# Batch 1's tanh and head copies at later experts, products ahead of routing steps, GpSimd's residual sums behind the heads' conversion

## The edit

Four things move in the engines' lists, and nothing is added or left out. On ScalarE batch 1's tanh goes from ahead of step 7's gelus to ahead of step 8's, and the four copies of the heads' high part from ahead of step 7's to ahead of step 11's. On VectorE the down-products of a step come ahead of its routing steps, the routing steps are spread to step 12 instead of 11, and the five parts of the exponential go with routing steps 5 to 9 instead of 3 to 7. On GpSimd both residual sums come behind the heads' conversion (`heads`); before, the sum of batch 0 stood ahead of batch 1's root, and both ahead of the conversion.

```diff
-SPREAD_A = 7
+SPREAD_A = 11
 WT_A, WT_B = 4, 13
-TANH = (None, 7)
-ROUTE_B = (6, 6, 6, 7, 7, 7, 8, 8, 9, 9, 10, 10, 10, 11)
+TANH = (None, 8)
+ROUTE_B = (6, 6, 6, 7, 7, 8, 8, 9, 9, 10, 10, 11, 11, 12)
...
@@ vector_program
                 if n == SPREAD_B[1]:
                     ve.wait_ge(g_hl, 1)
                     spread(1, 1)
-                for i, at in enumerate(ROUTE_B):
-                    if n == at:
-                        route(1, i)
-                        if 3 <= i < 8:
-                            exponential(1, i - 3)
                 if n == WT_B:
                     weights(1)
                 for d in downs_at(n):
                     down(d)
+                for i, at in enumerate(ROUTE_B):
+                    if n == at:
+                        route(1, i)
+                        if 5 <= i < 10:
+                            exponential(1, i - 5)
...
@@ pool_program
             for b in range(B):
                 norm_root(1, b)
+            heads()
+            for b in range(B):
                 residual(b)
-            heads()
```

## What the kernel has to compute

```python
h = x @ Wm + bm                        # x: layernorm of the residual stream
t = h.reshape(bs * L_ * H, HD)         # HD = 32
w = softmax(t @ expert_emb)            # 16 experts
topw, topi = top_k(w, 2)
hmid = gelu(einsum('td,edi->tei', t, W1) + b1)
eo = einsum('tei,eio->teo', hmid, W2) + b2
comb = (take_along_axis(eo, topi) * topw).sum(axis=1)
x = x + tanh(g_ffn[0]) * (comb.reshape(bs, L_, d) @ Wo + bo)
```

## Where the time went without the edit

| | us |
|---|---|
| median of 2 timed runs (161.18 and 168.26) | 164.72 |
| the profiled execution | 154.28 |
| its span on the slowest core (core 7) | 152.4 |
| TensorE busy in that span | 140.1 |
| ScalarE busy | 96.2 |
| VectorE busy | 95.8 |
| GpSimd busy | 52.3 |

### Its profile

One profiled execution on the slowest core, in us unless ns is written; L12 is line 12 of the kernel. 1 busy time (PEld: TensorE's weight loads), 2 busy tenths in 40 slices (PEclk: granted clock), 3 DMA queues, 4 the chain that ended last, 5 costly groups with the idle time before them and its releaser, 6 DMA issues.

```text
span 152.4 us, 2401 instructions; the slowest of 8 cores (148.8 to 152.4 us)
## 1 busy us (share of the span) xinstructions
PE 140.1 (92%) x860; PEld 69.9 (46%) x860; DVE 95.8 (63%) x202; ACT 96.2 (63%) x124; POOL 52.3 (34%) x46
## 2 busy tenths in 40 slices
PE   6999999999999999857999179999999999999992
PEld 1358586468888887621474012223222234222351
DVE  4009996996535557899937997897453334533372
ACT  3733488330022827799947995557779988799920
POOL 3001210004301018002304003688897366466650
PEclk9999999999999999998579965999999999999999
DMA  3999710008970000000007953375189633460001
GB/s 84 213 274 247 285 52 6 0 0 264 261 211 4 2 0 0 0 0 0 0 34 198 219 138 110 82 207 148 52 215 241 161 109 134 134 178 0 0 4 69
DMA packets 6546, 16.52 MB, mean 108 GB/s; under 512 B 1505, under 2 KB 2913, under 8 KB 6306
## 3 DMA queue, kind: packets, MB, share of 16 engines
q1 hardware_dynamic: 6534, 16.37, 39.2%
HBM read 15.58 MB, written 0.79 MB: 107 GB/s over the span
## 4 chain that ended last, share of the span: by engine, by line
PE 77%; DVE 8%; ACT 7%; POOL 4%; issue 2%; POOLq 0%; DVEq 0%
PE PS L353 17%; PE PS L337 16%; PE PS L582 5%; PE PS L571 5%; POOL W L1205 4%; PE PS L402 3%; PE PS L508 3%; ACT SPEC L1029 3%; PE PS L488 3%; DVE TS L734 3%; PE PS L426 3%; PE PS L594 2%; PE PS L372 2%; PE PS L392 2%; PE PS L542 2%; PE PS L302 2%
## 5 line engine op out<-in xcount | busy, mean ns | idle before, releaser
L1029 ACT ACTIVATE SPEC<-PS 128x1024 f32<-128x1024 f32 x40 | 38.8, 1031 | 7.5 <-PE PS L337 7.1
L337 PE MATMUL PS<-TS,EW 98*128 98x512 f16 x124 | 36.0, 411 | 6.9 <-ACT X L1029 3.6
L1205 POOL TENSOR_TENSOR W<-W,XA 128x512 f32<-128x512 f32 x18 | 23.4, 1298 | 18.7 <-DVE XA L829 17.6
L337 PEld LDWEIGHTS PS<-TS,EW 98*128 98x128 f16 x124 | 9.8, 101 | 39.3 <-ACT SPEC L1029 15.9
L353 PE MATMUL PS<-SPEC,E 128*32 128x512 f32 x152 | 21.3, 651 | 0.0
L1160 POOL TENSOR_TENSOR SM<-SM 128x2 f32<-128x2 f32 (+1 forms) x6 | 5.3, 876 | 40.2 <-DVE SM L667 24.6
L1205 POOL TENSOR_TENSOR W<-W,XT 128x512 f32<-128x512 f32 x10 | 12.8, 1285 | 9.0 <-DVE XT L829 8.4
L829 DVE SCALAR_TENSOR_TENSOR XA<-PS,CV,HW 128x512 f32<-128x512 f32 x10 | 7.4, 748 | 6.4 <-PE PS L353 5.0
L829 DVE SCALAR_TENSOR_TENSOR XA<-PS,CV,S 128x512 f32<-128x512 f32 x9 | 6.8, 751 | 7.1 <-PE PS L353 6.3
L1043 ACT ACTIVATE XT<-PS,CV 128x256 f32<-128x256 f32 x4 | 2.0, 564 | 11.8 <-PE PS L372 11.8
L1029 ACT ACTIVATE EWF<-PS 128x1024 f32<-128x1024 f32 x6 | 6.1, 1022 | 3.3 <-PE PS L337 3.3
(11 more groups left out here) (176 smaller groups left out, 253.8 us busy)
## 6 DMA issues: line engine op xcount, KB each, us to landing
S<-wtd SPq DMA_DIRECT2D x32, 128.0 KB, 2.9
HW<-wtd SPq DMA_DIRECT2D x32, 128.0 KB, 3.2
W<-in_w SPq DMA_DIRECT2D x2, 512.0 KB, 10.3
W<-in_w SPq DMA_DIRECT2D x1, 1024.0 KB, 7.0
EWF<-in_ew SPq DMA_DIRECT2D x1, 784.0 KB
E<-in_e SPq DMA_DIRECT2D x1, 640.0 KB, 12.4
CW<-in_cw SPq DMA_DIRECT2D x1, 512.0 KB, 5.2
X<-in_x SPq DMA_DIRECT2D x1, 512.0 KB, 8.2
```

Of the source, the lines that this page charges most:

```text
L337: m = pe.matmul(pre(k)[:, 512 * q:512 * q + 512], w, TS5[0:98, b, 2 * p + q, :, :].rearrange("p g n -> p (g n)"), start=True, stop=True)
L1029: ac.activation(HB[n % NH][p][:, :], pre(k), ACT.Gelu, scale=1.0 / (SC * SC)).then_inc(a_gelu, 1)
L1205: po.tensor_tensor(AC[b][:, :], AC[b][:, :], PR[n % 3][:, :], ALU.add).then_inc(g_ac, 1)
```

## Forecast, written ahead of the run

It took ScalarE's gelu pause as the bound, VectorE limiting the gain: at most 4.2 us, about 1 back, perhaps 0.5 to 1 from the clock, stated as 3.5 us (2.3%); with some weight on the lower level 159.5 us, between 150.5 and 165.5.

## On the chip

Change in run time: +2.7%.

The change made the kernel slower: the ratio to the kernel before is 1.027 (95% interval 1.018 to 1.035, so the loss is clear of the noise, but whether it exceeds 2% is not settled). The median is 158.29 us over 11 runs, beside 158.23 us over 10 runs of the kernel before; these medians mix disturbed runs of both, and the ratio leaves those out. The profiled execution took 158.31 us, before 154.28 us. Its slowest core is core 2 with a span of 156.4 us at a mean granted clock of 0.956; before it was core 7 with 152.4 us at 0.955, so the two profiles can be laid side by side.

What follows compares the result with a forecast made beforehand.

Steps and rivals of the forecast that it cites:

- a clock that falls less: TensorE's granted clock, 0.60 for 8.2 us behind ScalarE's pause, would fall less: perhaps 0.5 to 1 us gained.
- Up to 4.2 us come back from ScalarE.: Steps 7 to 9: moving the logits wait and head copies away lets step 7's gelus start at 82.9, not 87.04 us.
- less 1: Step 11: the head copies return on ScalarE, partly absorbed over three or four steps, costing back about 1 us.
- VectorE limits the gain, and its work stays.: Steps 7 to 9: VectorE, busy 3.84 of 4.1 and 7.28 of 8.2 us, limits the gain; its work stays.
- The first product: VectorE's first product, no longer behind routing steps, can come about 3 us before 89.75; GpSimd's sums start as much earlier.
- The residual sums cost 1.38 us each where GpSimd is idle either way: nothing.: GpSimd's residual sums, 1.38 us each, lie in idle time before and after the move: no gain or loss.
- The way to the other side that was named: Step 11's copies stop the up-products, TensorE idles, its clock falls again: costs 2.5 us, giving 167 us; slower: 0.08.

## Looking back

### Why the prediction was wrong

The prediction was 159.5 us, 3.2% under the median of 164.72 us that it was given (2.3% for the change, the rest for the lower of the times it saw); the kernel became 2.7% slower by the ratio.

**The main cause.** VectorE sets the pace of the stretch from batch 1's heads to the end of its routing, and two of the edits made VectorE's chain longer there. From VectorE's copies of the heads' high part to the second gelu of step 14 the kernel before takes 26.7 us and the changed one 31.3 (medians of eight cores). The larger cause is VectorE's own new order: with it alone undone the changed kernel fell from 1.027 to 1.0075 of the time before (1.002 to 1.013), and the stretch to 27.8 us. That order puts the last routing step behind the products of step 12, where TensorE needs its result at step 13, and lays more routing and exponential steps beside GpSimd's sums of products. The second is GpSimd's order: its two residual sums now run beside VectorE's four copies of the heads' high part, which took 4.01 us instead of 2.04, and the logits, the tanh and all products came later by that. With it alone undone the changed kernel fell to 1.012 (1.005 to 1.019) and the stretch to 28.5 us; alone in the kernel before it cost 0.8% (0.2 to 1.5). The intervals of the two ratios overlap, so the ranking rests on the stretch and on one more comparison: on one chip, cores at a granted clock of 0.98 to 0.99 span 151.0 to 152.5 us with VectorE's order new and GpSimd's old, 149.4 to 150.7 the other way round, and 148.6 to 150.2 in the kernel before.

**How VectorE's order costs.** In the changed kernel with GpSimd's old order, moving TensorE's transpose of the routing weights from step 13 to 14 took the time from 155.7 us to 153.8 (on two chips that differ little) and the stretch from 28.5 to 25.7. Cutting GpSimd's sums for seven experts to 64 of their 512 columns instead took the time to 151.8 us and the stretch to 25.9, and brought VectorE's steps of 1.4 to 1.5 us back to 0.4 to 0.5. So the late result and the slowed steps are one chain: either repair alone brings the stretch to about the length before.

**The clock.** The prediction expected 0.5 to 1 us from a clock that falls less. The slowest cores of both profiles have the same mean granted clock, 0.955 before and 0.956 after. In the changed kernel's slowest core the wait of 1.8 us for the last routing step was followed by two down-products in 3.15 us, in a stretch of 5.9 us at a mean granted clock of 0.71; on core 7, whose mean granted clock is 0.999, they took 1.92 us after the same wait. The fall of the clock adds to the loss but is not its origin: that core 7 spans 151.7 us, and core 0 of the kernel before, with 0.989, only 148.9.

**"Up to 4.2 us come back from ScalarE."** This is the step that failed first. ScalarE's pause was real and did move, but VectorE was busy for 3.84 of its 4.1 us and 7.28 of the next 8.2, and TensorE could not pass its third down-product before VectorE's first product. With ScalarE's changes alone TensorE waited 3.1 us for that product instead of 3.6 us for the gelu, ScalarE stood idle for 5.89 us a little later, and two executions took 152.35 and 154.39 us, beside 152.35 to 154.01 for the kernel before. In the stretch named above the change to ScalarE gave back 0.4 us (26.7 to 26.3, its size within the spread of the cores), not 4.2. The sum took the wait that ended last for the limit, and did not ask which would end last next. Its terms (4.2, less 1, plus 0.5 to 1) also make 3.7 to 4.2 us and not the 3.5 that it states.

**"VectorE limits the gain, and its work stays."** This named the right engine and gave it a fixed cost. Its busy time rose from 95.8 to 99.0 us with the same instructions. The first product was to come 3 us earlier than 89.75 us; it came at 88.61, since 2.0 of the 3 us went to the copies; with GpSimd's order undone it came at 86.51. So the 3 us were right for the products' new place, but the routing steps that they overtook ended later, and these set the end.

**"The residual sums cost 1.38 us each where GpSimd is idle either way: nothing."** This looked at GpSimd only, and read one of the two sums. Before, the same hazard stood in the trace: the four copies took 2.04 us, of which one piece ran beside GpSimd's subtraction, where the four of the low part, beside no work of GpSimd, took 1.18, and the residual sum of batch 0 took 3.37 us beside an operation of VectorE of 2.29 us, where that of batch 1 took 1.38.

On this the Trainium skill, SBUF — State Buffer, section Who interferes with whom, says that VectorE and GpSimd share one pair of ports, that it is taken for a whole instruction, and that the other engine blocks fully. By that rule copies and `tensor_scalar` in a two-port mode can collide with GpSimd, and so can operations with two SBUF inputs when GpSimd reads SBUF; reductions and operations with one SBUF input in the plain mode can't. The traces agree: the copies (line 734), a `tensor_scalar` (808) and two operations with two SBUF inputs (780 and 814) are lengthened by about 1 us each, while the products of line 829 (the expert's product times the token's weight), with one input in PSUM, keep 0.73 to 0.75 us beside GpSimd's sums.

**The way to the other side that was named** was that the four head copies on ScalarE at step 11 stop TensorE. They didn't: they ran from 93.55 to 96.1 us, and the next gelu followed at once. TensorE's wait of 2.15 us ahead of 95.04 us was for VectorE's product. The kernel did become slower, but by another way than this, so the warning was right by luck.

What stays open: GpSimd's order alone lengthens the stretch by 1.5 us, VectorE's beside ScalarE's new one by 2.2, and ScalarE's shortens it by 0.4, which gives 3.3 of the 4.6 us. How the other 1.3 us arise when GpSimd's and VectorE's orders meet was not taken apart; VectorE's order alone was not run, nor a kernel with both the later transpose and the short sums.

### What to carry to other kernels

Before moving work out of the way of one engine, lay the other engines' timelines beside the pause: if the next engine in the chain is busy throughout, the pause only changes its name. Work moved on GpSimd into idle time isn't free when VectorE is working on SBUF in that time; look at which VectorE operations it will lie beside and whether these are on the chain. When a list is reordered, check for each of its results at which step the consumer's list asks for it: one step later in the consumer was worth 1.5 us in the slowest core here.

### What the runs showed of the hardware

In these traces VectorE and GpSimd delay each other by whole instructions. A copy of 0.28 us took 1.15 to 1.27 us when GpSimd was in an operation of 1.3 us, and two residual sums back to back (2.60 us for both) let one copy through between them: GpSimd lost almost nothing and VectorE about 1 us for each of its short operations. The engine with the shorter operations paid: where VectorE was in a single operation of 2.29 us, it was GpSimd's residual sum that took 3.37 us instead of 1.38. The sums on 64 columns took 0.32 to 0.43 us, and lengthened VectorE's steps by 0.1 us or so.

Also, the reciprocal of 128x256 elements takes VectorE 1.74 us in all kernels here, where other operations of that size take 0.3 to 0.4; it is the costliest single step of the exponential on VectorE.
